# The last stage of a graph network: the residual sum moves into PSUM, and the second norm is shared differently

## The edit

The sum `zg + ps_i` becomes one more product into the open accumulation of `ps_i` (identity times `zg`, float32, 512 columns). One VectorE operation then reads `ps_i`, takes the maximum with 0 and adds `x` into `y`, so the tiles `sumv` and `act_row`, ScalarE's ReLU and GpSimd's addition are gone. The second norm of the four slices is now done by ScalarE (two) and GpSimd (two), with both of ScalarE's shifts made by one VectorE operation. The numbers of steps behind and the semaphores follow from that.

```diff
             def gamma(c, q, u):
                 pool.wait_ge(s_zn, c + 1)
                 if reused(c, 2):
-                    pool.wait_ge(s_sum, c - 1)
+                    pool.wait_ge(s_mm, c - 1)
                 pool.tensor_tensor(zg[:, u % 2, :], zn[:, u % 2, :], gamma_row[:, :], ALU.mult).then_inc(s_zg, 1)
-
-            def residual(c, q, u):
...
-                pool.tensor_tensor(y[:, u, :], act_row[:, u % 2, :], x[:, u, :], ALU.add).then_inc(s_y, 1)
...
-            run_chunks(pool, (gamma, 4), (residual, 7), (apply_second, 10))
+            run_chunks(pool, (gamma, 4), (apply_second, 9))
...
-            def total(c, q, u):
-                dve.wait_ge(s_zg, c + 1)
+            def relu_add(c, q, u):
                 dve.wait_ge(s_mm, c + 1)
...
-                dve.tensor_tensor(sumv[:, u % 2, :], zg[:, u % 2, :], ps_i[u % 2][:, :], ALU.add).then_inc(s_sum, 1)
+                dve.scalar_tensor_tensor(y[:, u, :], ps_i[u % 2][:, :], 0.0, x[:, u, :], ALU.max, ALU.add).then_inc(s_y, 1)
...
-            def apply_second(c, q, u):
+            def second_shifts(c, q, u):
...
-                dve.scalar_tensor_tensor(shift2[:, u, :], mv[1][:, u, 1, 0:1], -1.0, rs[1][:, u, 1:2], ALU.mult, ALU.mult).then_inc(s_shift2, 1)
-                if reused(c, SLOTS):
-                    dve.wait_ge(s_store[u], 16 * q)
-                dve.tensor_scalar(out[:, u, 0:F], y[:, u, 0:F], mv[1][:, u, 0, 0:1], rs[1][:, u, 0:1], ALU.subtract, ALU.mult).then_inc(s_out, 1)
-
-            run_chunks(dve, (second_inverse, 10), (first_stats, 1), (first_inverse, 2), (second_stats, 8),
-                       (first_moments, 1), (first_shifts, 2), (apply_second, 10), (second_moments, 8), (total, 5))
+                dve.scalar_tensor_tensor(shift2[:, u, :], mv[1][:, u, 0:2, 0], -1.0, rs[1][:, u, 0:2], ALU.mult, ALU.mult).then_inc(s_shift2, 1)
+
+            run_chunks(dve, (second_inverse, 9), (first_stats, 1), (first_inverse, 2), (second_stats, 7),
+                       (first_moments, 1), (first_shifts, 2), (second_shifts, 9), (second_moments, 7), (relu_add, 6))
...
-            def relu(c, q, u):
...
-                act.activation(act_row[:, u % 2, :], sumv[:, u % 2, :], ACT.Relu).then_inc(s_relu, 1)
-
             def apply_second(c, q, u):
...
-                act.activation(out[:, u, F:2 * F], y[:, u, F:2 * F], ACT.Identity, bias=shift2[:, u, 0:1],
-                               scale=rs[1][:, u, 1:2]).then_inc(s_out_act, 1)
-
-            run_chunks(act, (deviation(0), 2), (deviation(1), 9), (copy, 3), (normalise, 3), (relu, 6), (apply_second, 10))
+                for k in range(2):
+                    f = slice(k * F, (k + 1) * F)
+                    ins = act.activation(out[:, u, f], y[:, u, f], ACT.Identity, bias=shift2[:, u, k:k + 1],
+                                         scale=rs[1][:, u, k:k + 1])
+                ins.then_inc(s_out_act, 1)
+
+            run_chunks(act, (deviation(0), 2), (deviation(1), 8), (copy, 3), (normalise, 3), (apply_second, 9))
...
             def multiply(c, q, u):
                 pe.wait_ge(s_T, c + 1)
                 if reused(c, 2):
-                    pe.wait_ge(s_sum, c - 1)
+                    pe.wait_ge(s_y, c - 1)
...
-                    ins = pe.matmul(o, xT[:, u % 2, k * P:(k + 1) * P], wres[:, :], start=False, stop=k == K - 1)
-                ins.then_inc(s_mm, 1)
-
-            run_chunks(pe, (turn_z, 0), (turn, 2), (multiply, 4))
+                    ins = pe.matmul(o, xT[:, u % 2, k * P:(k + 1) * P], wres[:, :], start=False, stop=False)
+                ins.then_inc(s_xw, 1)
+
+            def add(c, q, u):
+                pe.wait_ge(s_zg, c + 1)
+                pe.matmul(ps_i[u % 2][:, :], S["ident"][:, :], zg[:, u % 2, :], start=False, stop=True).then_inc(s_mm, 1)
+
+            run_chunks(pe, (turn_z, 0), (turn, 2), (add, 5), (multiply, 4))
```

More of the change, by code:

```diff
@@ L1870, in finish @@
         shift = r.sb("shift", [P, SLOTS, K])
-        shift2 = r.sb("shift2", [P, SLOTS, 1])
+        shift2 = r.sb("shift2", [P, SLOTS, 2])
         zn = r.sb("zn", [P, 2, CH])
@@ L1874, in finish @@
         xT = r.sb("xT", [P, 2, CH])
-        sumv = r.sb("sumv", [P, 2, CH])
         y = r.sb("y", [P, SLOTS, CH])
-        act_row = r.sb("act_row", [P, 2, CH])
         out = r.sb("out", [P, SLOTS, CH])
@@ L1910, in finish @@
         s_mm = r.sem("mm")
-        s_sum = r.sem("sum")
-        s_relu = r.sem("relu")
+        s_xw = r.sem("xw")
         s_y = r.sem("y")
-        s_out = r.sem("out")
         s_out_pool = r.sem("out_pool")
@@ L1938, in store @@
             def store(c, q, u):
-                sp.wait_ge(s_out, c + 1)
                 sp.wait_ge(s_out_pool, c + 1)
@@ L1943, in store @@
                 sp.dma_start(rows(D["x4"], c), out[:, u, :]).then_inc(s_store[u], 16)
-            run_chunks(sp, (load_g, 0), (load_x, 1), (store, 12))
+            run_chunks(sp, (load_g, 0), (load_x, 1), (store, 11))
             for u in range(SLOTS):
@@ L1955, in gamma @@
                 if reused(c, 2):
-                    pool.wait_ge(s_sum, c - 1)
+                    pool.wait_ge(s_mm, c - 1)
                 pool.tensor_tensor(zg[:, u % 2, :], zn[:, u % 2, :], gamma_row[:, :], ALU.mult).then_inc(s_zg, 1)
-            def residual(c, q, u):
-                pool.wait_ge(s_relu, c + 1)
-                if reused(c, SLOTS):
-                    pool.wait_ge(s_out, c - SLOTS + 1)
-                    pool.wait_ge(s_out_pool, c - SLOTS + 1)
-                    pool.wait_ge(s_out_act, c - SLOTS + 1)
-                pool.tensor_tensor(y[:, u, :], act_row[:, u % 2, :], x[:, u, :], ALU.add).then_inc(s_y, 1)
             def apply_second(c, q, u):
@@ L2035, in first_shifts @@
                 dve.scalar_tensor_tensor(shift[:, u, :], mv[0][:, u, :, 0], -1.0, rs[0][:, u, :], ALU.mult, ALU.mult).then_inc(s_shift, 1)
-            def total(c, q, u):
-                dve.wait_ge(s_zg, c + 1)
+            def relu_add(c, q, u):
                 dve.wait_ge(s_mm, c + 1)
-                if reused(c, 2):
-                    dve.wait_ge(s_relu, c - 1)
-                dve.tensor_tensor(sumv[:, u % 2, :], zg[:, u % 2, :], ps_i[u % 2][:, :], ALU.add).then_inc(s_sum, 1)
+                if reused(c, SLOTS):
+                    dve.wait_ge(s_out_pool, c - SLOTS + 1)
+                    dve.wait_ge(s_out_act, c - SLOTS + 1)
+                dve.scalar_tensor_tensor(y[:, u, :], ps_i[u % 2][:, :], 0.0, x[:, u, :], ALU.max, ALU.add).then_inc(s_y, 1)
             def second_stats(c, q, u):
@@ L2088, in copy @@
                 if reused(c, 2):
-                    act.wait_ge(s_mm, c - 1)
+                    act.wait_ge(s_xw, c - 1)
                 act.activation(xT[:, u % 2, :], ps_x[u % 2][:, :], ACT.Copy).then_inc(s_T, 1)
@@ L2096, in normalise @@
                 row_affine(act, zn[:, u % 2, :], ps_z[u % 4][:, :], rs[0][:, u, :], shift[:, u, :]).then_inc(s_zn, 1)
-            def relu(c, q, u):
-                act.wait_ge(s_sum, c + 1)
-                if reused(c, 2):
-                    act.wait_ge(s_y, c - 1)
-                act.activation(act_row[:, u % 2, :], sumv[:, u % 2, :], ACT.Relu).then_inc(s_relu, 1)
             def apply_second(c, q, u):
```

## What the kernel has to compute

```python
out = _bn(out, bn_gamma, bn_beta)          # per feature, over all nodes
out = _ln(out, ln_gamma, ln_beta)          # per row: the first norm of this stage
identity = _bn(x @ res_W + res_b, bnres_gamma, bnres_beta)
layer = relu(out + identity)
x4 = _layernorm(x + layer)                 # per row: the second norm of this stage
```

## The kernel as it stood

| | |
|---|---|
| median of 3 runs | 5194.75 us (5191.16 to 5194.88) |
| the profiled execution's own time | 5191.08 us |
| its span in the trace | 5189.4 us |
| steady part of the last stage | about 4820 to 5140 us |
| of a stretch of 80 us there (4900 to 4980): GpSimd busy | 80.00 us |
| VectorE busy | 80.00 us |
| ScalarE busy | 64.36 us |
| share of the DMA engines, GB/s | 0.62, 193 |

### Profiler output for the unedited kernel

The page is one execution under the profiler, slowest core; times in us unless marked ns, Lnnn a source line. Parts: engine busy times, 40 slices in busy tenths (PEclk is TensorE's granted clock), DMA queues, the critical chain, the costliest instruction groups (busy, mean ns, idle before and its releaser), DMA issues. The chain is left out here.

```text
span 5189.4 us, 86801 instructions
## 1 busy us (share of the span) xinstructions
PE 3553.9 (68%) x19256; PEld 2859.3 (55%) x19343; DVE 3532.0 (68%) x11742; ACT 2243.2 (43%) x6086; POOL 3852.4 (74%) x3935
## 2 busy tenths in 40 slices
PE   5656566667777888799967765666666655655775
PEld 3444566645555555455556654666666655555665
DVE  6666566644445888788866654666666656666999
ACT  0111577743334666555546654222222211112887
POOL 6777677767776777677767774777777757775999
PEclk7777899989988999999989987555555557667998
DMA  5666456656665778544457794332332335566665
GB/s 132 152 150 148 132 153 156 150 166 199 196 193 182 207 207 207 121 134 133 133 157 209 205 171 119 70 69 66 69 70 66 69 104 154 154 155 133 191 193 163
DMA packets 473389, 757.66 MB, mean 146 GB/s; under 512 B 140994, under 2 KB 215886, under 8 KB 473234
## 3 DMA queue, kind: packets, MB, share of 16 engines
q1 hardware_dynamic: 351570, 519.68, 31.0%
q0 software_dynamic: 119168, 235.45, 24.3%
q10 hardware_dynamic: 2496, 0.89, 0.1%
HBM read 467.93 MB, written 287.71 MB: 146 GB/s over the span
## 5 line engine op out<-in xcount | busy, mean ns | idle before, releaser
L135 POOL DMA_INDIRECT e_src<-tmp_x,all_src_idx x784 | 772.6, 986 | 289.8 <-issue 235.3
L135 POOL DMA_INDIRECT n_agg<-tmp_agg,all_last_idx x784 | 762.1, 972 | 282.3 <-issue 236.9
L135 POOL DMA_INDIRECT n_agg<-tmp_att,all_last_idx x392 | 396.3, 1011 | 149.5 <-issue 119.2
L135 POOL DMA_INDIRECT e_src<-tmp_table,all_src_idx x392 | 370.2, 944 | 174.4 <-issue 119.2
L498 ACT ACTIVATE n_out<-n_y,n_shift,n_rs 128x128 f32<-128x128 f32 x1176 | 480.8, 482 | 0.0
L135 POOL DMA_INDIRECT e_dst<-tmp_a_dst,all_dst_idx x392 | 391.9, 1000 | 119.5 <-issue 119.5
L135 POOL DMA_INDIRECT e_src<-in_x,all_src_idx x392 | 381.3, 973 | 131.0 <-issue 118.9
L135 POOL DMA_INDIRECT n_peak<-tmp_peak,all_last_idx x392 | 376.2, 960 | 137.1 <-issue 93.2
L1647 PE MATMUL e_ps_h<-all_ident,e_src 128*128 128x128 f32 x392 | 106.9, 428 | 412.0 <-issue 335.6
L1836 PE MATMUL n_ps_t<-all_ident,n_part 128*128 128x128 f32 x784 | 224.9, 382 | 228.2 <-DVE n_part L1795 227.3
L1183 PE MATMUL e_ps_y<-e_basis,e_xT 128*128 128x512 f32 x784 | 354.7, 595 | 0.0
(11 more groups left out here) (292 smaller groups left out, 11807.3 us busy)
## 6 DMA issues: line engine op xcount, KB each, us to landing
tmp_x<-n_out SPq DMA_DIRECT2D x294, 256.0 KB
tmp_agg<-e_out SPq DMA_DIRECT2D x196, 256.0 KB
tmp_peak<-e_out SPq DMA_DIRECT2D x98, 512.0 KB
n_x<-tmp_x SPq DMA_DIRECT2D x196, 256.0 KB
tmp_table<-n_tab SPq DMA_DIRECT2D x98, 272.0 KB
tmp_att<-e_out SPq DMA_DIRECT2D x98, 272.0 KB
n_own<-tmp_table SPq DMA_DIRECT2D x98, 272.0 KB
e_keep<-tmp_keep SPq DMA_DIRECT2D x196, 128.0 KB
```

What stands on the lines that cost most here:

```text
L135: pool.indirect_dma_start(out[:, k * width:(k + 1) * width], None, table, bass.IndirectOffsetOnAxis(ap=index[:, k:k + 1], axis=0)).then_in ...
```

## Measured

The kernel now needs 0.89% less time.

| | before | after |
|---|---|---|
| median of 4 runs | 5192.95 us (5186.94 to 5194.88) | 5147.39 us (5145.33 to 5149.85) |
| ratio | | 0.9911, 95% interval 0.9891 to 0.9931 |
| the profiled execution's own time | 5191.08 us | 5148.86 us |
| its span in the trace | 5189.4 us | 5147.0 us |
| first operation of the last stage to the end of the span | 434.3 us | 377.6 us |

The kernel became 45.6 us faster. A chunk is measured as the mean distance from one start of GpSimd's gamma multiply to the next, over the 80 steps from the 11th chunk to the 91st.

The account below looks back on a forecast made before the run. The prediction took GpSimd to bound the last stage at 4.08 us a chunk, then TensorE at about 3.7 us; 0.36 us over about 88 chunks takes 32 us off 5194.75, giving 5162 us, range 5143 to 5183.

Parts of the forecast that it names:

- GpSimd is the limit before, and VectorE's full busy time is partly waiting: Last stage, steady part: GpSimd never idles, 4.08 us a chunk; VectorE's 937 ns shift looks like waiting for GpSimd's add.
- four GpSimd terms: GpSimd's work per 512-row chunk: gamma multiply 1.27 us, input addition 1.27 us, two normalised slices of 0.82 us each.
- about 2.9 us: GpSimd's time per chunk of the last stage once the 1.27 us addition is taken off it.
- After the change the shift loses its wait: VectorE's 4-element shift, 937 ns against 157 ns in an earlier stage; without its wait VectorE needs about 3 us a chunk.
- TensorE becomes the limit: Last stage after the change: the identity product adds 0.9 us to TensorE's 2.93 us a chunk, above the other engines.
- TensorE becomes the limit at about 3.7 us: TensorE's chunk time after the change: 3.83 us if nothing overlaps, somewhat less where busy time includes drains.
- somewhat less: Allowance on TensorE's 3.83 us a chunk for busy time that includes drains, giving about 3.7 us.
- The gain of 0.36 us holds for about 88 chunks, ramp and drain change little: Last stage: gain per chunk times chunks gives 32 us off 5194.75 us.
- The way to slower: VectorE's two small shifts meet a whole gamma multiply every chunk: 4.25 us a chunk, near 5210 us; chance of slower 0.05.

## Afterwards

### Why the prediction was right, and which size was off

Main cause: taking the addition of the input off GpSimd. In the kernel before, GpSimd's two 1.27 us operations and two slices of the second norm filled every chunk of 4.07 us without a pause. With its addition gone, and the sum still made by VectorE instead of TensorE, the last stage fell from 434.3 to 381.0 us; with the identity product as well it fell to 377.6 us. So 53.4 of the 56.8 us come without TensorE's help. The two other parts brought little alone: with only the sum moved to TensorE the last stage took 438.3 us, with only the second norm shared anew 429.4 us. No kernel took the addition away alone, as ScalarE's ReLU went with it; but ScalarE was busy 64.36 of 80 us in the kernel before, and GpSimd had no pause in which it could have waited for the ReLU.

- **GpSimd is the limit before, and VectorE's full busy time is partly waiting: right.** With the sum alone moved from VectorE to TensorE the kernel took 1.0023 of the time before, and VectorE's 4-element shift grew from 937 to 1572 ns, by about what had been taken off. The forecast's four GpSimd terms add up to 4.18 us, more than the chunk, since each operation starts a few hundredths of a us before the last one ends; so "about 2.9 us" were left for it where it was busy 2.82 us a chunk.
- **After the change the shift loses its wait: right in the steady part.** It took 131 ns there, and VectorE was busy 69.73 of 80 us.
- **TensorE becomes the limit: right.** It was busy 79.58 of 80 us. With the added product in bf16, 0.86 us cut to one short record, the last stage lost another 18.5 us; with a slice of the second norm given back to VectorE it stayed at 378.2 us.
- **"TensorE becomes the limit at about 3.7 us": the size that was off.** A chunk takes 3.51 us. The forecast added 0.9 us for the product, measured 0.86, to 2.93 us of TensorE busy time per chunk. From start to start the same other products need 2.65 us. In the kernel before, TensorE paused about twice a chunk, each time behind a record of 0.27 us; such records start 0.11 us apart where there is no pause, so each pause put about 0.16 us into the busy time that the next product would have overlapped. The forecast allowed for that ("somewhat less"), but took off 0.1 to 0.15 us where 0.28 was due.
- **"The gain of 0.36 us holds for about 88 chunks, ramp and drain change little": too small, too.** The gain is 0.56 us a chunk, 45.0 us over the 80 chunks in the middle. The ramp changed by 0.3 us up to the 11th chunk. But from the start of the multiply of the 91st of 98 chunks to the end the time fell from 48.9 to 37.5 us, 11.4 us: 4.8 us up to the start of the last multiply, and 6.6 us behind it, in the drain, where GpSimd did four additions and 14 slices before and 12 slices after.
- **The sum.** 45.0 + 11.4 + 0.3 us make the 56.8 us of the last stage (to 0.1), against 32 forecast. By that alone the kernel would have ended near 5138 us (5194.75 - 56.8), below the 5143 us at which the forecast's range begins. The median gain was 45.6 us: in the profiled pair the earlier stages, whose program is the same, took 14.3 us longer, for a reason that stays open. That the total of 5147 us came near the forecast 5162 us is in part luck. On another chip the medians of the same two kernels were 57.1 us apart.
- **The way to slower, VectorE's small shifts meeting the gamma multiply every chunk: did not come in the steady part.** GpSimd starts that multiply when TensorE frees `zg`, and in all 79 chunks of the steady part both shifts began while GpSimd was in its slices. It did come at both ends of the stage, where the order is another: six shifts up to 4812 us took 0.40 to 1.15 us and one in the drain 0.72 us, and each ended 0.02 us after a gamma multiply.

### What to carry to other kernels

Two engines that both read 100% busy need not be two limits: look for a tiny operation with a long duration on one of them, and price it by the same form elsewhere. When work moves to an engine that had idle time, add its cost to that engine's start-to-start time of one chunk (2.65 us here), not to its busy time (2.93 us), which includes the tail of the last record before each pause. Of a change with several parts, the one that relieves the limiting engine may bring nearly everything; here a sum on VectorE in place of the product on TensorE costs 3.4 us of a 57 us gain in the last stage.

### What the runs showed of the hardware

In these kernels VectorE's 4-element shift, whose two inputs lie in SBUF (the on-chip memory of the tiles), is held by a GpSimd operation with two SBUF inputs until that ends, and the hold counts as VectorE's busy time. Timeline of the kernel before, first VectorE's part, then GpSimd's:

```profile
4958.62 0.99 DVE L2035 SCALAR_TENSOR_TENSOR fin_shift<-fin_mv,fin_rs 128x4 f32<-128x4 f32 x1
4959.54 0.15 DVE L2066 SCALAR_TENSOR_TENSOR fin_shift<-fin_mv,fin_rs 128x1 f32<-128x1 f32 x1
```

```profile
4958.33 1.26 POOL L1965 TENSOR_TENSOR fin_y<-fin_act_row,fin_x 128x512 f32<-128x512 f32 x1
4959.59 1.63 POOL L1974 TENSOR_SCALAR fin_out<-fin_y,fin_mv,fin_rs 128x128 f32<-128x128 f32 x2
```

The shift ends at 4959.61 us, 0.02 after GpSimd's addition. So it was in all 79 chunks between 4820 and 5140 us: the shift took 0.76 to 1.07 us and ended 0.02 to 0.03 us after the addition. In the kernel before with only the sum moved to TensorE it ended at 4965.23 and the addition at 4965.21; there it had begun at 4963.63, still in the gamma multiply before, and was held through the rest of that and the whole addition. With only the second norm shared anew the ends were 4963.49 and 4963.46. The Trainium skill, page "SBUF — State Buffer", section "Who interferes with whom", says: "A DVE instruction with two SBUF inputs contends with a GpSimd instruction that reads SBUF". These three pairs agree, with shifts of 0.99 to 1.60 us.

GpSimd's slices also read SBUF, but have one tensor input. Timeline of the kernel after:

```profile
4952.67 1.57 POOL L1961 TENSOR_SCALAR fin_out<-fin_y,fin_mv,fin_rs 128x128 f32<-128x128 f32 x2
...
4953.07 0.13 DVE L2022 SCALAR_TENSOR_TENSOR fin_shift<-fin_mv,fin_rs 128x4 f32<-128x4 f32 x1
4953.12 0.15 DVE L2053 SCALAR_TENSOR_TENSOR fin_shift<-fin_mv,fin_rs 128x2 f32<-128x2 f32 x1
```

Both shifts run in the middle of a slice and take 0.13 and 0.15 us, unheld; in the 79 chunks between 4820 and 5100 us none took more than 0.16. Here the measurement differs from that sentence of the Trainium skill, and decides: in this kernel GpSimd's one-input slices held neither shift. Its gamma multiply, with two inputs, did: one shift in the drain of the kernel after took 0.72 us.

VectorE's own slice of the second norm went with a longer slice on GpSimd. GpSimd's slice beside it took 846 ns in the mean in the kernel before, and 961 with that one slice given back to VectorE in the kernel after; the chunk's other slice took 788 and 791.
